# Norm constant as a bias, value tiles seven and six in turn, preparation reordered, eight unread matmuls

### Which function is being tuned?

```python
def _layernorm(x, axis=-1, eps=1e-05):
    m = jnp.mean(x, axis=axis, keepdims=True)
    v = jnp.var(x, axis=axis, keepdims=True)
    return (x - m) / jnp.sqrt(v + eps)
...
    delta = jax.nn.softplus(dt_lr @ W_dt.T + dt_bias)
    A = -jnp.exp(A_log)
    dA = jnp.exp(jnp.einsum('bld,dn->lbdn', delta, A))
    dBu = jnp.einsum('bld,bln,bld->lbdn', delta, Bp, u)
...
    h = dA_t * h + dBu_t
...
    e = jnp.exp(scores - m)
    attn = e / (1.0 + jnp.sum(e, axis=-1, keepdims=True))
    out = jnp.einsum('bhqk,bhkd->bhqd', attn, V)
    out = out.transpose(0, 2, 1, 3).reshape(b, q_len, DIM)
    return out @ W_o.T
...
    ft = jax.nn.sigmoid(xt @ wf.T + c @ uf.T + bf)
    it = jax.nn.sigmoid(xt @ wi.T + c @ ui.T + bi)
    gt = jnp.tanh(xt @ wc.T + c @ uc.T + bc)
    c = ft * c + it * gt
...
    h = jnp.tanh(jnp.einsum('tbi,oi->tbo', x, wo) + c_final @ uo.T + bo)
```

### What does the change do?

- The norms' constant is no longer added to the variance by VectorE; it is the bias of ScalarE's square root. GpSimd sets it, in front of its other two constants.
- In the middle rounds of the attention an even round takes 7 new tiles and, of the odd round before it, 7 old ones; an odd round takes 6 new and 6 old.
- At the end of the preparation ScalarE takes the two last logarithms ahead of the decays, VectorE puts block 8 behind the last sums, and TensorE transposes block 8 ahead of the first decay tiles.
- `hold(n)` issues n matmuls of 128x128 by 256 columns, float32, whose result nothing reads: one ahead of the last head sum, three and one ahead of the last output projections, three behind the bias rows of the output layer.

```diff
--- before.py
+++ after.py
@@ -456,10 +456,10 @@
             transpose_du((3,))
             keys_less(7, 0)
             transpose_du((4, 5, 6, 7))
-            first_tiles()
-            transpose_du((8,))
             pe.wait_ge(keep["flag_set"], 1)
             keep["zeros"] = pe.value_load(keep["flag"][0:1, 0:1], min_val=0, max_val=1)
+            transpose_du((8,))
+            first_tiles()
             keys_less(7, 1)
             transpose_du((9, 10, 11, 12, 13))
 
@@ -657,15 +657,15 @@
             keys_part(5, 2)
             duT_out((4,))
             keys_part(6, 2)
+            duT_out((5,))
+            logarithm(4)
+            duT_out((6,))
+            logarithm(0)
             first_decays(0, (2,))
-            duT_out((5,))
             first_decays(0, (3,))
-            duT_out((6,))
-            logarithm(4)
             first_decays(1, (0,))
-            logarithm(0)
+            keys_part(7, 1)
             first_decays(1, (1,))
-            keys_part(7, 1)
             first_decays(1, (2, 3))
             keys_part(7, 2)
             second_decays((0, 1, 2, 3))
@@ -849,10 +849,11 @@
             sums(3, (0,))
             lost(4)
             sums(3, (1, 2, 3))
-            late_duT(dve, (7, 8))
+            late_duT(dve, (7,))
             deltas(4)
-            sums(4, (0, 1, 2, 3))
-            late_duT(dve, (9, 10, 11, 12))
+            sums(4, (0, 1, 2))
+            sums(4, (3,))
+            late_duT(dve, (8, 9, 10, 11, 12))
 
         def late_duT(dve, blks):
 
@@ -889,18 +890,16 @@
         for t in range(LT):
             dve.wait_ge(self.step, t + 1)
             dve.bn_aggr(self.mv[:, t, :], self.stats[:, t, :]).then_inc(self.step, 1)
-        dve.wait_ge(self.step, 2 * LT)
-        dve.tensor_scalar(self.std[:], self.mv[:, :, 1], EPS, None, ALU.add).then_inc(self.step, 1)
         dve.wait_ge(self.root, 1)
         dve.reciprocal(self.std[:], self.std[:]).then_inc(self.step, 1)
-        dve.wait_ge(self.step, 2 * LT + 2)
+        dve.wait_ge(self.step, 2 * LT + 1)
         for t in range(LT):
             dve.tensor_scalar(out(t), r(t), self.mv[:, t, 0:1], self.std[:, t:t + 1], ALU.subtract,
                               ALU.mult).then_inc(inc, 1)
 
-    def scalar(self, act):
-        act.wait_ge(self.step, 2 * LT + 1)
-        act.activation(self.std[:], self.std[:], ACT.Sqrt).then_inc(self.root, 1)
+    def scalar(self, act, eps):
+        act.wait_ge(self.step, 2 * LT)
+        act.activation(self.std[:], self.mv[:, :, 1], ACT.Sqrt, bias=eps).then_inc(self.root, 1)
 
 
 E_AT, W_AT, HS_AT, H0_AT, DA_AT = 120064, 163072, 179456, 181504, 181760
@@ -1024,7 +1023,8 @@
         MB, negI = here("MB", [P, LT, S2], BF16), here("negI", [P, P], BF16)
         x1T, qpart, qraw = here("x1T", [P, DK, CH]), here("qpart", [P, DK, 3, CH], BF16), here("qraw", [P, DK, CH])
         q_first, q_second = here("q_first", [P, HP, CH]), here("q_second", [P, HP, CH], BF16)
-        rt = here("root_table", [P, 4])
+        rt = here("root_table", [P, 8])
+        eps = rt[:, 4:5]
         norm = Norm1(nc, ctx)
         PB = 12
         PT = here("PT", [P, PB, HP, CH])
@@ -1146,11 +1146,12 @@
 
         def batch(u, b):
 
-            old, new = (PV_LAST if u == U - 1 else PV_MID)[b]
+            old, new = (PV_LAST if u == U - 1 else PV_ODD if u % 2 else PV_EVEN)[b]
             old, new = [(u - 1, i) for i in old if u], [(u, i) for i in new]
             return [x for both in zip_longest(old, new) for x in both if x]
 
-        PV_MID = (((7, 8), (0, 1)), ((9, 10), (2, 3, 4)), ((11, 12), (5, 6)))
+        PV_ODD = (((7, 8), (0, 1)), ((9, 10), (2, 3)), ((11, 12), (4, 5)))
+        PV_EVEN = (((6, 7), (0, 1)), ((8, 9, 10), (2, 3, 4)), ((11, 12), (5, 6)))
         PV_LAST = (((7, 8, 9), (0, 1)), ((10, 11, 12), (2, 3, 4)), ((), (5, 6)), ((), (7, 8)), ((), (9, 10)),
                    ((), (11,)), ((), (12,)))
         STEPS = ["MMMMMMMMMMEMEEMEEMEMEEMVMMVMEMEVMEMEEM"] + ["EMEEMEEMVMEMEEEMVMEMEEEMV"] * (U - 3) + [
@@ -1329,7 +1330,8 @@
                 group_out(len(GROUPS) - 1)
                 act.activation(rt[:, 0:1], keep["ident"][:, 0:1], ACT.Sqrt)
 
-                norm.scalar(act)
+                act.wait_ge(s["row_set"], 1)
+                norm.scalar(act, eps)
                 value_out(0)
                 value_out(1)
                 value_out(2)
@@ -1364,7 +1366,7 @@
                 x_from_psum(U - 1)
                 act.activation(rt[:, 1:2], keep["ident"][:, 0:1], ACT.Sqrt)
                 act.wait_ge(keep["ffn_loaded"], 16 * FFN_LOADS)
-                norm2.scalar(act)
+                norm2.scalar(act, eps)
                 act.activation(rt[:, 2:3], keep["ident"][:, 0:1], ACT.Sigmoid)
                 for k in range(DK):
                     act.wait_ge(s["x2T_in"], k + 1)
@@ -1377,7 +1379,7 @@
                     act.wait_ge(s["h_in"], t + 1)
                     act.activation(hh[:, t, :], h_ps[t][:, 0:D], ACT.Tanh).then_inc(s["h_done"], 1)
                 act.activation(rt[:, 3:4], keep["ident"][:, 0:1], ACT.Sqrt)
-                norm3.scalar(act)
+                norm3.scalar(act, eps)
                 act.wait_ge(s["res_done"], 2)
                 act.dma_start(out[P:CH, :], res[:, 1, :]).then_inc(s["stored"], 16)
 
@@ -1449,6 +1451,7 @@
                 pool.wait_ge(s["summed"], ALL)
                 pool.wait_ge(pre["bc_st"], 32)
                 pool.dma_start(MB[:], scratch["zeros"].rearrange("t p n -> p t n")).then_inc(s["mask_loaded"], 16)
+                pool.memset(eps, EPS).then_inc(s["row_set"], 1)
                 pool.memset(mcols[:], 0.0).then_inc(s["row_set"], 1)
                 pool.memset(onerow[:], 1.0).then_inc(s["row_set"], 1)
                 for m in range(DK):
@@ -1463,7 +1466,7 @@
                     pool.wait_ge(s["q_step"], at + 3)
                     pool.tensor_tensor(qpart[:, m, 2, :], qraw[:, m, :], qpart[:, m, 1, :], ALU.subtract).then_inc(
                         s["q_step"], 1)
-                pool.wait_ge(s["row_set"], 2)
+                pool.wait_ge(s["row_set"], 3)
                 for u in range(1, U):
                     row_parts(pool, u)
 
@@ -1607,6 +1610,8 @@
                 def out_proj(g):
 
                     for t in range(LT):
+                        if g == G - 1:
+                            hold(3 if t == 0 else 1)
                         pe.wait_ge(s["on_done"], g + 1 + (t if g == G - 1 else 0))
                         mm = pe.matmul(o_ps[t], X[:, g, t * P:(t + 1) * P], keep["wo"][:, g, :], start=False,
                                        stop=(g == G - 1), skip_group_check=True)
@@ -1660,16 +1665,23 @@
                             head_sum(0)
                             head_sum(1)
                     assert k == RING, k
+                    hold(1)
                     head_sum(G - 1)
                     out_proj(G - 1)
 
+                def hold(n):
+
+                    for _ in range(n):
+                        pe.matmul(pB[2][:, 0, :], keep["ident"][:], x1[:, 0, :], start=True, stop=True)
+
                 def feed_forward():
 
                     w, last = keep["w"], len(FFN) - 1
-                    pe.wait_ge(s["row_set"], 2)
+                    pe.wait_ge(s["row_set"], 3)
                     pe.wait_ge(s["on_done"], G - 1 + LT)
                     for t in range(LT):
                         pe.matmul(h_ps[t][:, 0:D], onerow[:], keep["bo"][:], start=True, stop=False, skip_group_check=True)
+                    hold(3)
                     for k in range(DK):
                         for t in range(LT):
                             pe.wait_ge(s["x2_done"], t + 1)
@@ -1830,7 +1842,7 @@
                         u, a = ring_item(k)
                         if u == 0 and a is None:
                             both(0)
-                            dve.wait_ge(s["row_set"], 2)
+                            dve.wait_ge(s["row_set"], 3)
                             row_parts(dve, 0)
                         elif u == U - 1 and a is None:
                             both(U - 1)
```

### What does the profiler show before the change?

The page is one execution under the profiler, slowest core; times in us unless marked ns, Lnnn a source line. Parts: engine busy times, 40 slices in busy tenths (PEclk is TensorE's granted clock), DMA queues, the critical chain, the costliest instruction groups (busy, mean ns, idle before and its releaser), DMA issues.

```text
span 443.7 us, 7232 instructions; the slowest of 8 cores (441.2 to 443.7 us)
## 1 busy us (share of the span) xinstructions
PE 399.5 (90%) x2717; PEld 248.0 (56%) x2717; DVE 367.1 (83%) x407; ACT 323.7 (73%) x479; POOL 174.1 (39%) x126
## 2 busy tenths in 40 slices
PE   3989979766399999999999999999999999999885
PEld 2545434525366666566665656668874555555454
DVE  1784999999798899999999999996479988887334
ACT  2558999979987979797979797850345777776533
POOL 0010069585768166666666666680030000000000
PEclk9999989888599999999999999998899999999968
DMA  7576200243050001010101010399228992000000
GB/s 178 129 209 205 89 0 0 57 86 75 5 146 11 1 1 49 1 47 1 49 3 47 1 49 1 104 156 157 40 62 136 132 227 37 1 2 2 0 1 27
DMA packets 23008, 28.03 MB, mean 63 GB/s; under 512 B 7938, under 2 KB 18531, under 8 KB 22564
## 3 DMA queue, kind: packets, MB, share of 16 engines
q1 hardware_dynamic: 21628, 26.57, 26.9%
q0 software_dynamic: 144, 0.82, 1.1%
q10 hardware_dynamic: 1200, 0.14, 0.2%
HBM read 23.41 MB, written 4.12 MB: 62 GB/s over the span
## 4 chain that ended last, share of the span: by engine, by line
PE 50%; DVE 16%; issue 14%; ACT 12%; DMA 4%; POOL 2%; SPq 0%; DVEq 0%; ACTq 0%; POOLq 0%
PE tiled_ps L1484 9%; DVE weighted L1772 8%; PE pv_ps L1623 6%; PE max_ps L1554 5%; PE exp_ps L1589 5%; PE sum_ps L1501 4%; PE in_ps L302 4%; PE out_ps L1522 4%; DVE h L1795 3%; PE v_ps L1535 2%; DMA w_in<-in_WinT 2%; DMA scratch_kd<-kpart 1%; PE h_ps L1515 1%; DMA ident<-in_ident 1%; PE z_ps L346 1%
## 5 line engine op out<-in xcount | busy, mean ns | idle before, releaser
L1772 DVE TENSOR_TENSOR weighted<-tiled_ps,duT 128x1024 f32<-128x1024 f32 x112 | 130.0, 1210 | 7.0 <-PE tiled_ps L1484 6.9
L1484 PEld LDWEIGHTS tiled_ps<-ident,decay 128*128 128x128 f32 x888 | 96.9, 142 | 47.7 <-ACT decay L1313 32.8
L1313 ACT ACTIVATE decay<-S,A 128x896 f32<-128x896 f32 x120 | 114.5, 1036 | 2.1 <-DVE duT L863 2.1
L1484 PE MATMUL tiled_ps<-ident,decay 128*128 128x128 f32 x888 | 110.9, 277 | 0.8 <-DVE duT L863 0.8
L1358 ACT ACTIVATE PT<-exp_ps 128x512 f32<-128x512 f32 (+1 forms) x104 | 56.3, 595 | 25.8 <-PE exp_ps L1589 25.2
L1810 DVE TENSOR_REDUCE half<-max_ps 128x1 f32<-128x802 f32 x64 | 61.2, 989 | 10.4 <-PE max_ps L1554 10.1
L1501 PE MATMUL sum_ps<-weighted,Bm 128*2 128x512 f32 x448 | 58.3, 592 | 4.4 <-DVE weighted L1772 4.4
L1402 POOL TENSOR_TENSOR hC<-h,C_spread 128x512 f32<-128x512 f32 x26 | 30.9, 1189 | 57.6 <-DVE h L1795 57.6
L1795 DVE TENSOR_TENSOR_SCAN h<-dA,dBu 128x514 f32<-128x514 f32 x32 | 44.4, 1390 | 1.0
L1391 POOL TENSOR_TENSOR dBu<-du_own,B_spread 128x1024 f32<-128x1024 f32 x16 | 38.3, 2396 | 1.1 <-DMA B_spread<-scratch_bcd 1.1
L1589 PE MATMUL exp_ps<-Qg,Kg 102*128 102x256 bf16 (+1 forms) x208 | 33.7, 273 | 0.7 <-DVE Qg L1824 0.7
(11 more groups left out here) (205 smaller groups left out, 579.4 us busy)
## 6 DMA issues: line engine op xcount, KB each, us to landing
Kg<-scratch_kd SPq DMA_DIRECT2D x24, 200.1 KB
scratch_kd<-kpart SPq DMA_DIRECT2D x6, 384.0 KB, 4.6
B_spread<-scratch_bcd SPq DMA_DIRECT2D x8, 256.0 KB, 3.9
xT<-in_xT_before SPq DMA_DIRECT2D x4, 451.0 KB, 8.1
C_spread<-scratch_bcd SPq DMA_DIRECT2D x7, 256.0 KB, 3.6
mask_first<-in_mask SPq DMA_DIRECT2D x1, 1601.0 KB, 13.4
ctx<-in_ctxT SPq DMA_DIRECT2D x3, 512.0 KB, 11.4
pos_all<-in_kpos SPq DMA_DIRECT2D x1, 800.5 KB, 7.8
```

The costliest lines, as they stand in the source:

```text
L1313: act.activation(E[:, q % EB, d, :], S[:, d, p * SW:(p + 1) * SW], ACT.Exp, scale=A[:, d, n:n + 1]).then_inc(s["exp_done"], 1)
L1484: mm = pe.transpose(tiled[p % TB][:, j, d * P:(d + 1) * P], E[:, (SPANS * n + b * SPANS // NB) % EB, d, at:at + P], keep["ident"][:])
L1772: dve.tensor_tensor(W[:, p % WB], tiled[p % TB][:], duT[:, 2 * i:2 * i + 2, :], ALU.mult).then_inc(s["mult_done"], 1)
```

### How fast was the old version?

| what | value |
|---|---|
| profiled execution, its own time | 445.45 us |
| span of the profiled (slowest) core | 443.7 us |
| spans of the eight cores | 441.2 to 443.7 us |
| PE busy | 399.5 us (90%) |
| DVE busy | 367.1 us (83%) |
| ACT busy | 323.7 us (73%) |
| POOL busy | 174.1 us (39%) |
| share of PE in the chain that ended last | 50% |
| share of DVE, issue, ACT in it | 16%, 14%, 12% |
| PE pv_ps (products with values) in it | 6% |

### What did the forecast say?

The prediction took the changed stages to lie one behind the other on the path, so gains add: 1.5 + 1.3 + 2.2 + 0.2 = 5.2 us. Expecting some loss to shifted waits, it said 439.1 us, between 437.7 and 441.6.

### Faster or slower?

Faster: a run takes 1.3% less time than it did.

The changed kernel took 438.35 us (median of 4 runs, 437.59 to 439.01) beside 444.24 us for the kernel before in the same comparison: a ratio of 0.9871, 95% interval 0.9847 to 0.9896, or 5.7 us less. Timed once more later it took 439.66 us beside 446.87 us: 0.9836 (0.9791 to 0.9881). In some executions the cores of one die run slower, whatever the kernel; ratios, intervals and mean spans leave these out, the medians count them (444.24 is 443.98 without). The profiled execution took 437.59 us, its slowest core 435.7 us.

What follows compares the result with a forecast made beforehand.

Steps and rivals of the forecast that it cites:

- the preparation: End of the preparation: earlier fourth logarithm and earlier small key part were to save 1.5 us, carried through the main loop.
- the values: Attention's products with values: TensorE carries the chain; rounds 1, 3 and 5 each lose the odd tile's 0.43 us, 1.3 us.
- the tail: From the last head sum on: full clock at the gates, last projection, transposes and a dropped addition were to give 2.2 us.
- The first half: Preparation: the fourth logarithm moves up, but VectorE's sum also needs GpSimd's subtraction, so it starts 1.2 us sooner.
- The second half: Preparation: the small key part that held TensorE comes earlier too, giving up to another 0.5 us.
- carried through the main loop: Main loop: it has no fixed start of its own, so the preparation's 1.5 us would be kept through it.
- the third norm: Third norm, counted apart from the tail's 2.2 us: a gain of 0.2 us.
- The first gates: Tail: sixteen instructions at 2.4 GHz would take 3.46 us instead of 4.79, a gain of 1.3 us.
- The dropped addition: Tail, second norm: no longer adding the norms' constant on VectorE gives 0.25 us.
- The first norm: First norm: hidden behind value tiles, so its change gives nothing.
- The way to end slower: Tail and main loop: clock falls anyway, unread matmuls delay transposes over 1 us, main loop starts 3 us late: about 446 us.

### Why was the prediction right?

Forecast were 439.1 us between 437.7 and 441.6, and faster; measured are 438.35 us. The time was right, while each of its three terms was off, and the misses partly cancelled: the preparation gave 1.1 to 1.4 us more than forecast, the values 0.4 less. That the forecast is within 0.8 us is in part luck.

**The main cause** is the sum of three gains on the chain, one behind the other: 2.6 to 2.9 us at the end of the preparation, 0.9 us in the products with values, and 1.9 to 2.7 us in the tail. Each was shown by taking it out alone. With the preparation's old orders the kernel took 443.13 us, and the stretch from ScalarE's exponential of the fourth piece to VectorE's last transposed block went from 25.0 back to 27.9 us (27.6 in the kernel before). Without the eight matmuls whose result nobody reads it took 441.83 us, and the stretch from the last head sum to the last output matmul went from 16.07 to 17.85 us on the middle one of the eight cores, up to 19.3 on others. With the old tiles it took 440.31 us, which the timing can't tell from the changed kernel, but the rounds took 82.66 us again instead of 81.73. The changed kernel took 438.35 and 439.66 us in its two comparisons, with ratios of 0.9871 and 0.9836.

**The preparation: 1.5 us forecast, 2.6 to 2.9 measured; this term was the most mis-sized.** The step said that the fourth piece's logarithm moves up and GpSimd's subtraction then limits it to 1.2 us, and that the small key part which holds TensorE gives up to 0.5 more. (ScalarE makes that copy of a piece of the keys, and TensorE needs it before it may transpose blocks 9 to 13 of the weighted inputs.) The first half was nearly exact: on the middle core VectorE's last sums ended 1.2 us sooner (20.6 us behind ScalarE's exponential before, 19.4 after). The second half was wrong. I had read ScalarE's order without counting its table loads. Bringing the two logarithms together takes two of four loads of 1.28 us off the way to the key part. It comes 2.9 us sooner on the middle core. TensorE, which had stood 8.4 us for it, no longer waits for it, and starts on block 9 1.8 us sooner (2.3 against the changed kernel with its old orders), held now by its own first decay tiles. Putting only the two loads back, with the logarithm still early, cost everything: the stretch was 28.0 us and the kernel took 442.89 us. So the order of ScalarE's functions, through TensorE's release, sets this stage. TensorE's clock has a part: in the kernel before, 17 unread matmuls in TensorE's 8.4 us gap kept it at 2.4 GHz and shortened the stretch from 27.6 to 27.1 us, with nothing else changed. I had not counted it either. The new orders of VectorE and TensorE were not tested apart from ScalarE's with its loads saved. That the gain would be carried through the main loop was right: it took 171.45 us before and 171.43 after.

**The values: 1.3 us forecast, 0.93 measured.** The step said that TensorE sets the pace, the odd fifth tile costs 0.43 us, and three rounds lose it: that is what the chain shows. But 0.12 us of each is lost again at once. The transposes of the row maxima, four instructions later in the chain, take 0.56 us where they took 0.44. GpSimd prepares their input in four small steps behind VectorE's minimum; with a shorter product TensorE arrives as the last one ends (347.05, transposes at 347.19) and no longer 0.5 us later. That this wait is the 0.12 is read from the rows, not tested alone.

**The tail: 2.2 us forecast for it and 0.2 for the third norm; the profiled core gave 1.8 and 0.08, the middle core 2.7.** The mechanism was right. TensorE's clock falls to 1.2 GHz after it stood nearly idle at the last head sum (busy 0.67 us of 2), and the eight unread matmuls fill the idle time (busy 1.97 of 2) and keep it at 2.4 GHz: it was 1.00 over the whole tail, and the stretch was 16.07 us on all eight cores, where before it had been 17.8 to 19.1. On the profiled core each part was forecast somewhat too large. The first gates, 1.3 us forecast, gave 1.07 (4.79 to 3.72 us), since sixteen instructions at full clock took 3.72 us and not twice the 1.73 of eight. The dropped addition, 0.25 us forecast, gave 0.11 (0.53 before and 0.42 after, from the end of the aggregate to the reciprocal). The instruction removed from VectorE takes 0.17 us, but ScalarE's root with the constant as a bias vector takes 0.29 us instead of 0.20. The Trainium skill, "ScalarE: Activation LUTs", section "What ACT_TABLE_LOAD costs", has a pointer operand of one value a row add about 93 ns to an activation; the rows agree, with 0.09 us. The middle core gave more than the forecast, as five of the eight cores had lost more to the low clock before. The third norm gave 0.08 us, not 0.2, because ScalarE is not ready sooner: its table load and the small root behind it now end just as the root may start.

```profile
430.52 1.28 ACT L1381 ACT_TABLE_LOAD   x1
...
431.54 0.30 DVE L892 BATCH_NORM_AGGREGATE n_mv<-n_stats 128x2 f32<-128x6 f32 x2
431.82 0.20 ACT L1381 ACTIVATE root_table<-ident 128x1 f32<-128x1 f32 x1
431.93 0.28 ACT L902 ACTIVATE n_std<-n_mv,root_table 128x2 f32<-128x2 f32 x1
```

The three last unread matmuls end at 420.50, 0.25 us after the second norm's output (419.26 and 0.99 long). So they may delay the transposes slightly; two of them might do, which was not tried.

**The first norm** was forecast to give nothing, as TensorE works on value tiles meanwhile; from its first statistics to the first maxima it is 7.58 us after and 7.65 us in the kernel before with its preparation gap filled (middle cores; the trace of the kernel before itself has the clock dip there). Within 0.07 us, right.

**The way to end slower**, a clock that falls all the same and a main loop that starts late, did not occur: the clock did not fall in the tail, and although the first decays came later (first tiles at 112.93 instead of 107.66), the main loop started sooner.

### What carries over to other kernels?

When instructions of ScalarE are reordered, write the table each one needs beside it and count the loads ahead of whatever releases another engine; here two loads of 1.28 us decided a gain of nearly 3 us. Where TensorE idles a few microseconds ahead of matmuls on the chain, unread matmuls that fit the gap can hold its clock, and they are worth what the matmuls behind them lose at half speed. Compare stretches that begin behind the last variable wait, core by core: they resolved 0.1 us where the device times scattered by 2 us.

### What did the hardware show that was not expected?

ScalarE's waits for the key parts' stores to land were 1.0 to 7.7 us in all per core, over executions and cores of kernels that are alike up to there. They move what follows, and are part of the scatter between cores: in six of the eight profiled executions the cores that waited longer tended to have the longer spans, in the other two, the changed kernel's first among them, hardly or not. In the kernel with the preparation's orders back, one of them:

```profile
92.80 0.22 ACT L501 CAST kpart<-in_ps 128x65 bf16<-128x65 f32 x1 [3.87 <-DMA scratch_kd<-kpart]
```

In the profiled execution of the kernel before, with all cores in dense matmuls of the output projection, the granted clock was 0.81, neither of the two usual levels:

```profile
308.00:310.00 2.00, 2.00 (x9) 1.72 (x8) 0.00 (x0) 0.00 (x0) 0.00 (x0) 0.81 0.99 139
```

It stayed there from about 305 us into the first maxima on cores 0 to 3 and ended sooner on cores 4 to 7. The Trainium skill, "TensorE: Matmul & The Clock Gate", section "Seeing it yourself", tells of a peak-current limit at 13/16 (81%) of the full clock for dense matmuls on several cores of a die; the level in the trace agrees. But none of the seven other profiled executions, with the same projection, had it there on any core (from the start of its first to that of its last matmul the stage took 14.6 us on the middle core of each, 15.4 in this one). What sets it off stays open. It is one reason why the two traces differ by more than the change did.
